# Three stages of a graph network: loops written out, and routing in groups of 2, 4, 5 and 5 graphs

## The diff under test

The loops of the graph attention (on ScalarE, TensorE and VectorE) and of the attention (on all engines that take part) become Python loops: each turn is written out, and what depended on a loop's counter is a constant. In the attention a memset ahead of one reduction, and its tile, are gone too.

The routing is written out as well and works in groups of 2, 4, 5 and 5 graphs. The normalising moves from VectorE to ScalarE, as one activation for each tile with scale and shift, straight to its place: the slot and the copy are gone. GpSimd works out the shift, and takes the power in pieces of at most 16 columns. TensorE transposes the next graph before it takes the logits of this one. VectorE does the statistics of the third group behind the route of the first, and those of the fourth behind the route of the second. Each group's logits, route and scatters are ended before the next group's.

```diff
@@ -391,7 +391,7 @@
             for jt in range(T):
                 values(0, jt)
             turn(0)
-            with act.Fori(1, B - 1) as b:
+            for b in range(1, B - 1):
                 turn(b)
             turn(B - 1)
             collect(B - 1, H - 1)
@@ -500,7 +500,7 @@
                         turn_adj(b + 1)
 
             turn(0)
-            with pe.Fori(1, B - 1) as b:
+            for b in range(1, B - 1):
                 turn(b)
             turn(B - 1)
 
@@ -627,7 +627,7 @@
             turn(0)
             start = chain.k
             turns_links = 1 + 1 + 1 + 2 + H
-            with dve.Fori(1, B - 2) as b:
+            for b in range(1, B - 2):
                 chain.turn(start, b - 1, turns_links)
                 turn(b)
                 assert chain.k == turns_links, chain.k
@@ -650,12 +650,13 @@
     gate_w = sb("gate_w", [P, E])
     gate_b = sb("gate_b", [P, E])
     stats = sb("r_stats", [P, T, 6])
-    mv_slot = sb("r_mv_slot", [P, T, 2])
     mv = sb("r_mv", [P, NT, 2])
     rstd = sb("r_rstd", [P, NT])
     wait_spot = sb("r_wait_spot", [P, 1])
     xn = sb("r_xn", [P, NT, D])
-    xn_slot = sb("r_xn_slot", [P, 2, T, D])
+    neg_one = sb("r_neg_one", [P, NT])
+    neg_mean = sb("r_neg_mean", [P, NT])
+    shift = sb("r_shift", [P, NT])
     xnT = sb("r_xnT", [P, 2, N])
     upper = sb("upper", [P, P], BF16)
     all_ones = sb("all_ones", [P, P], BF16)
@@ -684,7 +685,6 @@
     stats_ready = sem("r_stats_ready")
     rstd_ready = sem("r_rstd_ready")
     xn_ready = sem("r_xn_ready")
-    xn_copied = sem("r_xn_copied")
     xnT_pe = sem("r_xnT_pe")
     xnT_ready = sem("r_xnT_ready")
     logit_pe = sem("logit_pe")
@@ -699,14 +699,11 @@
     dest_ready = sem("dest_ready")
     scattered = sem("scattered")
 
-    QUARTERS = 4
-
-    def tiles(q):
-        return slice(q * NT // QUARTERS, (q + 1) * NT // QUARTERS)
-
-    def pairs(q):
-
-        return q * B // 2 // QUARTERS, (q + 1) * B // 2 // QUARTERS
+
+    GROUPS = [range(0, 2), range(2, 6), range(6, 11), range(11, 16)]
+
+    def tiles(g):
+        return slice(GROUPS[g].start * T, GROUPS[g].stop * T)
 
     with nc.Block() as block:
         @block.sync
...
@@ -735,113 +733,120 @@
             chain.link(nc.gpsimd.iota(spare_i[:], pattern=[[P, NT]], base=E * CAP, channel_multiplier=1))
             nc.gpsimd.tensor_copy(spare[:], spare_i[:]).then_inc(consts_ready, 1)
 
-            def deviations(q):
-                pool.wait_ge(stats_ready, q + 1)
-                nc.gpsimd.tensor_tensor(rstd[:, tiles(q)], mv[:, tiles(q), 1], neg_half[:, 0:NT // QUARTERS], ALU.pow)\
-                  .then_inc(rstd_ready, 1)
-
-            def scatter(q):
-                pool.wait_ge(dest_ready, q + 1)
-                for n in range(q * NT // QUARTERS, (q + 1) * NT // QUARTERS):
+            def deviations(g):
+                n = tiles(g)
+                pool.wait_ge(stats_ready, g + 1)
+                for k in range(n.start, n.stop, 16):
+                    part = slice(k, min(k + 16, n.stop))
+                    nc.gpsimd.tensor_tensor(rstd[:, part], mv[:, part, 1], neg_half[:, 0:part.stop - k], ALU.pow)
+                chain.link(nc.gpsimd.tensor_tensor(neg_mean[:, n], mv[:, n, 0], neg_one[:, n], ALU.mult))
+                nc.gpsimd.tensor_tensor(shift[:, n], neg_mean[:, n], rstd[:, n], ALU.mult).then_inc(rstd_ready, 1)
+
+            def scatter(g):
+                pool.wait_ge(dest_ready, g + 1)
+                n = tiles(g)
+                for k in range(n.start, n.stop):
                     nc.gpsimd.indirect_dma_start(out=expert_in[:, :],
-                                                 out_offset=bass.IndirectOffsetOnAxis(ap=dest_u[:, n:n + 1], axis=0),
-                                                 in_=xn[:, n, :], in_offset=None).then_inc(scattered, 16)
+                                                 out_offset=bass.IndirectOffsetOnAxis(ap=dest_u[:, k:k + 1], axis=0),
+                                                 in_=xn[:, k, :], in_offset=None).then_inc(scattered, 16)
 
             deviations(0)
             deviations(1)
-            deviations(2)
             pool.wait_ge(zeroed, E * 16)
             scatter(0)
+            deviations(2)
+            scatter(1)
             deviations(3)
-            scatter(1)
             scatter(2)
             scatter(3)
             pool.wait_ge(scattered, NT * 16)
 
         @block.scalar
         def _(act):
-            for q in range(QUARTERS):
-                with act.Fori(*pairs(q)) as pair:
-                    for s in range(2):
-                        b = pair * 2 + s
-                        act.wait_ge(xn_ready, b + 1)
-                        nc.scalar.activation(xn[:, bass.ds(b * T, T), :], xn_slot[:, s], ACT.Copy).then_inc(xn_copied, 1)
-                        act.wait_ge(xnT_pe, b + 1)
-                        nc.scalar.activation(xnT[:, s, :], psum.banks[s], ACT.Copy).then_inc(xnT_ready, 1)
-                act.wait_ge(top_ready, q + 1)
-                nc.scalar.activation(prob[:, tiles(q)], prob[:, tiles(q)], ACT.Exp).then_inc(prob_ready, 1)
+            def normalise(b):
+                for k in range(b * T, (b + 1) * T):
+                    m = nc.scalar.activation(xn[:, k, :], x_all[:, k, :], ACT.Identity, scale=rstd[:, k:k + 1],
+                                             bias=shift[:, k:k + 1])
+                m.then_inc(xn_ready, 1)
+
+            def move(b):
+                act.wait_ge(xnT_pe, b + 1)
+                nc.scalar.activation(xnT[:, b % 2, :], psum.banks[b % 2], ACT.Copy).then_inc(xnT_ready, 1)
+
+            def exponentials(g):
+                act.wait_ge(top_ready, g + 1)
+                nc.scalar.activation(prob[:, tiles(g)], prob[:, tiles(g)], ACT.Exp).then_inc(prob_ready, 1)
+
+            for g, graphs in enumerate(GROUPS):
+                act.wait_ge(rstd_ready, g + 1)
+                for b in graphs:
+                    normalise(b)
+                    if b > graphs.start:
+                        move(b - 1)
+                move(graphs.stop - 1)
+                exponentials(g)
+            act.wait_ge(prob_ready, len(GROUPS))
 
         @block.tensor
         def _(pe):
+            def turn(b):
+                pe.wait_ge(xn_ready, b + 1)
+                if b > 1:
+                    pe.wait_ge(xnT_ready, b - 1)
+                for it in range(T):
+                    m = nc.tensor.transpose(psum.banks[b % 2][:, it * P:(it + 1) * P], xn[:, b * T + it, :], ident[:])
+                m.then_inc(xnT_pe, 1)
+
+            def logits(b):
+                pe.wait_ge(xnT_ready, b + 1)
+                for it in range(T):
+                    n = b * T + it
+                    m = nc.tensor.matmul(psum.logit[:, n * E:(n + 1) * E], xnT[:, b % 2, it * P:(it + 1) * P], gate_w[:],
+                                         start=True, stop=True)
+                m.then_inc(logit_pe, 1)
+
+            def places(g):
+                if g == 0:
+                    pe.wait_ge(consts_ready, 1)
+                pe.wait_ge(hot_ready, g + 1)
+                n = tiles(g)
+                hot_g = hot_bf[:, n].rearrange("p n e -> p (n e)")
+                cols = slice(n.start * E, n.stop * E)
+                nc.tensor.matmul(psum.place[:, cols], upper[:], hot_g, start=True, stop=True)
+                nc.tensor.matmul(psum.count[:, cols], all_ones[:], hot_g, start=True, stop=True).then_inc(count_pe, 1)
+
             pe.wait_ge(w_in, 32)
-            for q in range(QUARTERS):
-                with pe.Fori(*pairs(q)) as pair:
-                    for s in range(2):
-                        b = pair * 2 + s
-                        pe.wait_ge(xn_ready, b + 1)
-                        for it in range(T):
-                            m = nc.tensor.transpose(psum.banks[s][:, it * P:(it + 1) * P], xn_slot[:, s, it, :], ident[:])
-                        m.then_inc(xnT_pe, 1)
-                    for s in range(2):
-                        b = pair * 2 + s
-                        pe.wait_ge(xnT_ready, b + 1)
-                        for it in range(T):
-                            m = nc.tensor.matmul(psum.logit[:, bass.ds((b * T + it) * E, E)],
-                                                 xnT[:, s, it * P:(it + 1) * P], gate_w[:], start=True, stop=True)
-                        m.then_inc(logit_pe, 1)
-                if q == 0:
-                    pe.wait_ge(consts_ready, 1)
-                pe.wait_ge(hot_ready, q + 1)
-                hot_q = hot_bf[:, tiles(q)].rearrange("p n e -> p (n e)")
-                cols = slice(q * NT * E // QUARTERS, (q + 1) * NT * E // QUARTERS)
-                nc.tensor.matmul(psum.place[:, cols], upper[:], hot_q, start=True, stop=True)
-                nc.tensor.matmul(psum.count[:, cols], all_ones[:], hot_q, start=True, stop=True).then_inc(count_pe, 1)
+            for g, graphs in enumerate(GROUPS):
+                turn(graphs.start)
+                for b in graphs:
```

(87 more changed lines are left out.)

## What the kernel has to compute

```python
x = x + graph_attention(layernorm(x), adj)   # 8 heads, masked by adj, softmax, sigmoid at the end
x = x + experts(layernorm(x))                # each token goes to its best of 8 experts
x = x + graph_convolution(layernorm(x), adj)
x = x + attention(layernorm(x))              # 4 heads x 4 causal softmaxes, gate, small network
```

```python
logits = x @ gate_w + gate_b
probs = jax.nn.softmax(logits, axis=-1)
idx = jnp.argmax(probs, axis=-1)
one_hot = jax.nn.one_hot(idx, E, dtype=jnp.float32)
pos = (jnp.cumsum(one_hot, axis=0) * one_hot).sum(-1).astype(jnp.int32) - 1
kept = pos < C
buf = jnp.zeros((E, C, D), dtype=h.dtype).at[idx, pos_safe].set(x, mode='drop')
```

## The kernel as it stood

| | us |
|---|---|
| median of 3 runs (lowest, highest) | 2369.81 (2355.83, 2376.6) |
| the profiled execution's own time | 2356.32 |
| its span | 2354.6 |
| TensorE busy | 2045.1 (87%) |
| VectorE busy | 1644.2 (70%) |
| ScalarE busy | 1186.2 (50%) |
| GpSimd busy | 547.4 (23%) |
| instructions in the trace | 45233 |

### One profiled run, no edit

The page is one execution under the profiler, slowest core; times in us unless marked ns, Lnnn a source line. Parts: engine busy times, 40 slices in busy tenths (PEclk is TensorE's granted clock), DMA queues, the critical chain, the costliest instruction groups (busy, mean ns, idle before and its releaser), DMA issues.

```text
span 2354.6 us, 45233 instructions
## 1 busy us (share of the span) xinstructions
PE 2045.1 (87%) x13299; PEld 1298.3 (55%) x13363; DVE 1644.2 (70%) x4989; ACT 1186.2 (50%) x2764; POOL 547.4 (23%) x542
## 2 busy tenths in 40 slices
PE   6999999999955299556699999999999999999982
PEld 5888888888845177333334444444444444444431
DVE  4888888888876100387457878878777887777753
ACT  4666666666622144244244555555554555555541
POOL 0000000000027600375101322322322322223223
PEclk9999999999975599777788999999999999999985
DMA  3223222323121322110111101111101111101100
GB/s 123 95 80 92 79 94 72 103 65 109 41 90 44 106 89 77 46 32 20 34 35 35 31 15 40 40 35 39 34 20 33 40 35 40 37 12 37 40 1 9
DMA packets 86129, 123.44 MB, mean 52 GB/s; under 512 B 22997, under 2 KB 47705, under 8 KB 85977
## 3 DMA queue, kind: packets, MB, share of 16 engines
q1 hardware_dynamic: 80728, 107.85, 16.0%
q0 software_dynamic: 5248, 13.64, 1.9%
HBM read 70.32 MB, written 19.14 MB: 38 GB/s over the span
## 4 chain that ended last, share of the span: by engine, by line
PE 20%; issue 17%; DVE 8%; POOL 6%; ACT 1%; POOLq 0%; DVEq 0%; ACTq 0%
PE banks L1976 4%; PE banks L1980 3%; PE banks L1959 3%; PE banks L2016 2%; POOL r L1844 2%; DVE a_top L2145 2%; PE banks L2040 2%; PE banks L2045 2%; POOL mixw L1835 1%; PE banks L1962 1%; PE banks L2001 1%; DVE a_y L2196 1%; POOL a_yc L1846 1%; PE banks L2034 1%; POOL a_yc L1845 1%
## 5 line engine op out<-in xcount | busy, mean ns | idle before, releaser
L1876 ACT ACTIVATE a_prob<-banks,exp_scale 128x512 f32<-128x512 f32 x640 | 425.9, 686 | 423.7 <-PE banks L1959 290.5
L459 PEld LDWEIGHTS banks<-value,weight 128*128 128x128 f32 x4096 | 470.5, 192 | 32.3 <-issue 30.8
L459 PE MATMUL banks<-value,weight 128*128 (+1 forms) x4096 | 478.2, 276 | 1.4 <-ACT value L335 1.3
L2139 DVE CUSTOM_DVE_ANT_0 banks<-banks,mask_wide 128x512 f32<-128x512 f32 (+1 forms) x512 | 310.8, 641 | 87.8 <-issue 85.6
L557 DVE SCALAR_TENSOR_TENSOR weight<-q_row,k_steep,adjT 128x512 f32<-128x512 f32 x512 | 350.2, 746 | 14.8 <-issue 9.4
L2016 PE MATMUL banks<-k,q 96*128 96x512 f16 (+3 forms) x1024 | 255.6, 310 | 20.0 <-DVE a_top L2139 5.7
L1959 PE MATMUL banks<-q,k 98*128 98x512 f16 x640 | 249.8, 392 | 15.7 <-issue 13.7
L344 ACT ACTIVATE head_share<-banks,rden 128x128 f32<-128x128 f32 x512 | 146.0, 368 | 177.4 <-DVE rden L568 177.3
L1976 PE MATMUL banks<-a_prob,a_v 128*32 128x512 f32 x1280 | 186.0, 655 | 4.3 <-DVE att L2162 2.2
L2016 PEld LDWEIGHTS banks<-k,q 96*128 96x128 f16 x1024 | 89.5, 100 | 168.0 <-DVE a_top L2139 64.5
L1844 POOL TENSOR_TENSOR r<-s,neg_half 128x16 f32<-128x16 f32 x32 | 93.0, 2905 | 381.8 <-DVE s L2089 381.8
(11 more groups left out here) (310 smaller groups left out, 3508.9 us busy)
## 6 DMA issues: line engine op xcount, KB each, us to landing
q_row<-q_spread SPq DMA_DIRECT2D x128, 256.0 KB, 3.9
room<-in_adj_dram SPq DMA_DIRECT2D x16, 1024.0 KB, 5.9
q<-q_hi SPq DMA_DIRECT2D x128, 128.0 KB, 2.3
q<-q_lo SPq DMA_DIRECT2D x64, 128.0 KB, 2.3
expert_in<-zero SPq DMA_DIRECT2D x8, 640.0 KB, 6.3
rows<-expert_in SPq DMA_DIRECT2D x8, 640.0 KB, 4.0
expert_out<-y POOLq DMA_DIRECT2D x8, 640.0 KB, 3.2
x_all<-in_x_dram SPq DMA_DIRECT2D x16, 256.0 KB, 2.9
```

The costliest lines, as they stand in the source:

```text
L459: m = nc.tensor.matmul(bank_o[h % 2][:, it // 2, it % 2, :], weight[:, h % 2, jt, it * P:(it + 1) * P], value[:, b % 2, jt, h, :], start=( ...
L1876: nc.scalar.activation(prob[:, prob_slot(par, g), n, :], score_bank(g, n), ACT.Exp, scale=exp_scale[:, 0:1]).then_inc(prob_ready, 1)
L2139: nc.vector.tensor_tensor_reduce(out=ps[:, 0:width], in0=ps[:, 0:width], in1=mask_wide[:, N - width:N], scale=1.0, scalar=-3e38, op0=ALU.a ...
```

## Timing with the edit

The edit saved 1.2% of the run time.

| | before | after |
|---|---|---|
| median, us (lowest, highest; 4 runs each) | 2362.82 (2353.07, 2376.6) | 2335.06 (2331.32, 2343.84) |
| span of the profiled execution, us | 2354.6 | 2331.2 |

The ratio of the times is 0.9879, with a 95% interval of 0.9847 to 0.9911: 1.2% faster, 27.8 us by the medians and 23.4 us between the two profiled executions.

A forecast was written before the change was run, and what follows sets the result against it. Three stages had three limits: TensorE in the graph attention, TensorE and VectorE feeding each other in the attention, GpSimd's scatters in the routing. 5 + 35 + 9 = 49 us off 2369.81 gave 2320 us, range 2275 to 2358.

The forecast's parts named there:

- the term of 35 us: Attention: 16 us of loop edges on TensorE over seven passes and 19 us beyond the edges, 35 us for the stage.
- The graph attention, 5 us: Graph attention: TensorE is booked for 340.00 of 340.00 us, so removing the loop frees little, about 5 us.
- hidden edges: Graph attention: about 5 us of loop edges that the modelled ends hide.
- The attention's edges, 16 us: Attention: the loop's edge on TensorE, 6 waits for issue of 2.3 us each, makes 16 us over seven passes.
- VectorE's register operations, 19 us: Attention: constants remove register operations of 75 ns before VectorE's instructions, where it idles 84.1 us on issue; 19 us taken.
- TensorE's idle share of 4%, the cap on the forecast: Attention: TensorE's idle share of 4% caps the stage's gain at some 45 us over about 1,180 us.
- The routing, 9 us: Routing: the first scatter comes at about 694 in place of 711.66; of 17 us about 9 stay.
- The hole that was feared behind the first group's eight scatters: Routing: eight scatters last only 10 us while five graphs' statistics and a route need some 14.
- The other side, near 2400 us: Unrolled code: each of 28 turns waits 2 to 3 us for its code, time near 2400 us; slower 0.07.

## Looking back

### Why the prediction was right about the direction and too high in size

The forecast was 2320 us, 49 us off: 5 in the graph attention, 35 in the attention, 9 in the routing. Measured were 2335.06 us beside 2362.82, 27.8 us off (ratio 0.9879, 0.9847 to 0.9911). The time lies inside the stated 2275 to 2358 us, but in good part by luck: the term of 35 us brought 6.8 in the traces, that of 9 brought 13.2, and the range is wide enough to hold even the kernel with the attention alone written out (2354.86 us).

**The main cause of the measured outcome.** The kernel is 1.2% faster because the routing's last scatter starts 13.2 us earlier (109.0 us after the routing's beginning in place of 122.2), and because TensorE has no jump back in the attention's loop any more: six jumps had cost 22.6 us. The second gain arrives only in small part, 6.8 us: five other turns are now long, mostly by stretches at a granted clock of 1.2 GHz, and take 20.9 us. With TensorE alone put back into the attention's loop, and all else as changed, the kernel took 2359.11 us, not told apart from the kernel before (ratio 0.9957 to 1.002; 11.6 us over the changed kernel in the traces, 24 by the medians); with the attention alone written out it took 2354.86 beside 2364.45 us, and with the new routing alone, and 105 idle instructions put ahead of the old loop so that TensorE stood only once behind each jump, 2350.29 beside 2362.68.

**The graph attention, 5 us: 1.7 us at most.** TensorE is busy without a gap there, and that was read rightly; the forecast then allowed for hidden edges all the same. The jump back of its loop takes 0.215 us in the trace, and a turn 39.75 us with it and 39.62 without: 1.7 us over 13 jumps, which in the two traces compared a longer first turn took up. The kernel before brings in no code from 130 to 590 us, so the body of one turn is kept. With seven turns in the body, the one jump took 3.64 us.

**The attention's edges, 16 us: they are 22.6 us, and belong to TensorE.** The forecast counted waits of 2.3 us over seven passes. There are six jumps, and each makes its turn 3.6 to 3.9 us longer (71.8 to 72.1 beside 68.14 us). Part of that time lies in stretches at the lower clock behind the stand, 6.8 us of them in such a turn in place of 3.4; a wait in the list doesn't show it.

**VectorE's register operations, 19 us: none.** This is the step that failed. VectorE's 84.1 us of issue ahead of a reduction were taken for register work on the path, which constants would remove. They were waiting for TensorE all along: the wait stood on a memset ahead of the reduction, and 82.9 of the 84.1 us end 0.03 us behind TensorE's semaphore, while register operations fill 0.4 us. With the memset gone the same line shows 102.9 us of waiting for TensorE, and a plain turn went from 68.14 to 68.0 us. TensorE sets the turn: it idles 1.5 us in a plain one, and as long in a kernel with the old loops whose trace lacks no matmul. Nor was TensorE's idle share of 4%, the cap on the forecast, a reserve: more than half of it stayed (11.6 us from 1300 to 1800 us, in place of 19.1).

**Given back: not in the forecast.** Over five long turns the changed kernel loses 20.9 us against turns of 68.0 us, 2.9 of them in two waits for a small transfer that took 3.4 us in place of 1.8 as a piece of code came in beside it. A turn of 72.4 us has a granted clock of 0.91, a plain one 0.97; in one stretch of 6.8 us TensorE started 32 matmuls at 1.2 GHz, and 55 in the same stretch of a plain turn at 2.4 GHz, after 47 matmuls in the 6.8 us before in both. Over the first 13 turns TensorE idles about 11.6 us less than before, but is at 1.2 GHz for 85.3 us in place of 71.7, and 6.5 us are left. With the routing in four groups of four graphs, and the same code of TensorE in the attention, other turns were long. That the lower clock makes these turns long is shown; what lets it fall in one turn and not in the next stays open.

**The routing, 9 us: 13.2 us.** The first scatter was put at 694 us and came at 692.6. The hole that was feared behind the first group's eight scatters didn't come, as a graph's statistics take 1.32 us written out in place of 2.05. Only the powers did, 5.9 us. In four equal groups the last scatter came 7.0 us later than in groups of 2, 4, 5 and 5.

**The other side, near 2400 us, named the right thing in the wrong place.** It had every written-out turn wait 2 to 3 us for its code. TensorE didn't wait for straight code: 29 pieces came in during the graph attention from 130 to 590 us, and its turns didn't grow. In the attention it waited twice, 2.9 us in all, for data that landed late beside a piece of code. The waits were in the old loop, behind each jump. They also made the routing alone *slower*: with the new routing and the old loops the kernel took 2381.7 us beside 2364.45 (ratio 1.0048 to 1.0107), as an estimated 150 more instructions ahead of the loop had moved it within its pieces of code and TensorE stood a second time behind each of the six jumps (7.3 us of waits), and more turns ran at the lower clock. With 105 idle instructions more it took 2350.29 us, and the second stand was gone. A gain of 13 us in one stage was outweighed by the place of another stage's loop.

The Trainium skill bears on this in "Runtime: NRT & Kernel Launch", section "Instruction fetch mechanics": an engine's sequencer brings in the next part of its code while it executes the current one, in blocks of 16 KiB, 256 instructions; TensorE's instruction memory has 128 KiB; a taken branch whose target isn't in the current window of two blocks has to wait for it. The traces agree on the blocks and on the wait: the 29 pieces in the changed kernel have 16,384 bytes each, and one pass of the attention's loop before (1389 to 1529 us) brings in 9 of them, 0.15 MB. On the window of two blocks they differ: one turn of the graph attention's loop is 682 instructions of TensorE in the trace, more than the 512 of two blocks, and that loop brings in none.

What was not settled: by the medians the routing, with the graph attention, gave 20 us on top of the attention (2354.86 to 2335.06 us), by the traces 13 in the routing. The profiled execution of the kernel before was 6.5 us shorter than its median, that of the changed kernel 2.1, and the attention, up to the start of its last turn, takes 1029.9, 1033.8 and 1037.0 us in the three traces with it written out, 1040.5 to 1047.2 in the four with a loop and one stand a jump: its gain of 6.8 us in one pair of traces is known to a few us only. Of the 31 us that moving the code gave, 13.3 lie in the six turns with a jump, in the two profiled executions; the others lie in long turns at the lower clock, there and gone, and in executions without a trace.

### What to carry to other kernels

A hardware loop is cheap as long as its body is kept, and here cost 3.6 to 3.9 us a jump where the body was brought in anew: look for instruction transfers during the loop, and for the engine's first idle time behind the jump, before writing loops out. A change of the code ahead of such a loop moves it, so a stage's gain is judged by that stage's marks, and a whole time that goes the other way is first searched for in the loops behind. Straight code isn't always free either: look for small transfers that land late beside a piece of code. Before issue time is taken for work that can go, look at the instruction ahead: it may carry the wait. Here 84 us of issue on VectorE were waiting for TensorE, which idled 1.5 us of a 68 us turn, and were worth nothing.

### What the hardware showed unexpectedly

Adding 105 instructions that do nothing, in TensorE's idle time, made a kernel 31 us faster (2381.7 to 2350.29 us), as a second stand behind each of six jumps went (7.3 us in all), and with it long turns at the lower clock. A TensorE jump has a record of 0.215 us where the body is kept, 3.5 to 3.9 us in the attention before, where it isn't (3.3 to 4.2 over the other runs), and 0.083 us where the loop ends. A small transfer that lands 1.8 us behind its issue took 3.3 to 3.7 us in 12 cases of four traces, in each of which a piece of code began 1.1 to 1.6 us behind the issue.
